# Two row norms of a graph network: GpSimd normalises two of every four blocks of rows beside ScalarE

**Trace summary.** The page is one execution under the profiler, slowest core; times in us unless marked ns, Lnnn a source line. Parts: engine busy times, 40 slices in busy tenths (PEclk is TensorE's granted clock), DMA queues, the critical chain, the costliest instruction groups (busy, mean ns, idle before and its releaser), DMA issues.

```text
span 778.4 us, 17166 instructions
## 1 busy us (share of the span) xinstructions
PE 624.4 (80%) x5018; PEld 499.9 (64%) x5018; DVE 590.6 (76%) x1906; ACT 275.5 (35%) x645; POOL 508.3 (65%) x568
## 2 busy tenths in 40 slices
PE   3434999979899508999999888999999888999871
PEld 2221989969799305777667666677666666677661
DVE  4998779799795888877767777777777777777456
ACT  2045777747673593222212121221211121221205
POOL 2033777767678516777777777777777777777740
PEclk9999999989999858999999999999999999999955
DMA  5014232222221022223222222222222222232212
GB/s 146 0 61 118 79 79 77 76 64 76 62 73 41 0 86 72 66 70 78 64 68 64 67 66 65 67 72 74 65 67 67 65 67 64 67 73 57 69 25 82
DMA packets 37241, 52.53 MB, mean 67 GB/s; under 512 B 11067, under 2 KB 25026, under 8 KB 37218
## 3 DMA queue, kind: packets, MB, share of 16 engines
q0 software_dynamic: 17792, 36.47, 18.3%
q1 hardware_dynamic: 16636, 13.60, 6.0%
q10 hardware_dynamic: 2790, 2.20, 1.1%
HBM read 46.62 MB, written 5.60 MB: 67 GB/s over the span
## 4 chain that ended last, share of the span: by engine, by line
POOL 30%; issue 21%; DVE 19%; PE 16%; DMA 7%; ACT 3%; DVEq 2%; SPq 1%; POOLq 1%; ACTq 0%
POOL keys_room L526 30%; PE z_ps L762 7%; DMA keys_room<-x_dram,idx 6%; DVE keys_room L1061 3%; PE ring_ps L753 3%; PE misc L859 2%; DVE sum L1082 2%; PE ring_ps L886 2%; DVE oh_src L1060 2%; DVE Y L1082 1%; DVE stats L1204 1%; DVE keys_room L1021 1%; PE z_ps L900 1%; DVEq L1082 1%; DVE sum L1154 1%
## 5 line engine op out<-in xcount | busy, mean ns | idle before, releaser
L526 POOL DMA_INDIRECT keys_room<-x_dram,idx x364 | 345.4, 949 | 136.5 <-issue 127.9
L859 PE MATMUL misc<-Xparts,sum 128*128 128x384 bf16 x1300 | 230.9, 329 | 3.1 <-DVE keys_room L1231 3.1
L1222 DVE TENSOR_TENSOR sum<-misc,node_id 128x3200 bf16<-128x3200 f32 x54 | 188.1, 3485 | 15.3 <-PE misc L847 15.3
L859 PEld LDWEIGHTS misc<-Xparts,sum 128*128 128x128 bf16 x1300 | 128.6, 100 | 77.5 <-DVE keys_room L1231 4.2
L683 ACT COPY late<-ring_ps 128x384 f32<-128x384 f32 x104 | 49.8, 479 | 328.8 <-PE ring_ps L886 328.8
L886 PE MATMUL ring_ps<-room,keys_room 128*128 128x96 f32 x832 | 128.6, 283 | 41.6 <-DMA keys_room<-x_dram,idx 41.3
L762 PE MATMUL z_ps<-room,Xparts 128*128 128x216 bf16 x1200 | 153.2, 259 | 10.8 <-DVE Y L1082 10.8
L886 PEld LDWEIGHTS ring_ps<-room,keys_room 128*128 128x128 f32 x832 | 114.7, 194 | 59.8 <-DMA keys_room<-x_dram,idx 53.0
L443 POOL DMA_INDIRECT late<-xs_dram,idx x128 | 122.6, 958 | 43.3 <-issue 38.3
L607 ACT CAST room<-ring_ps 128x300 bf16<-128x300 f32 x288 | 114.4, 412 | 45.3 <-PE ring_ps L753 35.5
L762 PEld LDWEIGHTS z_ps<-room,Xparts 128*128 128x128 bf16 x1200 | 113.4, 99 | 21.9 <-DVE Y L1082 12.0
(11 more groups left out here) (179 smaller groups left out, 487.4 us busy)
## 6 DMA issues: line engine op xcount, KB each, us to landing
types<-in_edge_type_dram SPq DMA_DIRECT2D x111, 64.0 KB
keys_room<-x_dram,idx POOLq DMA_INDIRECT x364, 2.5
late<-xs_dram,idx POOLq DMA_INDIRECT x128
x_dram<-Xs SPq DMA_DIRECT2D x6, 256.0 KB
out_dram<-Y SPq DMA_DIRECT2D x24, 64.0 KB
xs_dram<-Xparts SPq DMA_DIRECT2D x1, 1248.0 KB
xs_dram<-Xparts SPq DMA_DIRECT2D x1, 1056.0 KB
W<-in_L_gnn_weight_dram ACTq DMA_DIRECT2D x1, 512.0 KB, 5.5
```

The lines of the kernel that those rows point to most:

```text
L526: g.indirect_dma_start(G[:, q, :], None, x1_dram[:, :], bass.IndirectOffsetOnAxis(ap=idx[:, b, j:j + 1], axis=0)).then_inc(s_g[q], 16)
L859: last = t.matmul(misc[0][:, 0:3 * D], oh_pick[:, n, h, :], Xparts[:, h, :, :].rearrange("p c f -> p (c f)"), start=(h == 0), stop=(h == H ...
L1222: v.tensor_tensor(oh_pick[:, n, :, :], misc[1][:, n * P:(n + 1) * P].unsqueeze(1).to_broadcast([P, HB, P]), node_id[:, :].unsqueeze(2).to_ ...
```

**Starting point.**

| | before |
|---|---|
| median of 3 runs | 779.77 us (779.12 to 780.6) |
| the profiled execution | 780.56 us, span 778.4 us |
| PE busy | 624.4 us (80%) |
| DVE busy | 590.6 us (76%) |
| POOL busy | 508.3 us (65%) |
| ACT busy | 275.5 us (35%) |
| chain that ended last | POOL 30%, issue 21%, DVE 19%, PE 16%, DMA 7%, ACT 3% |

**Task.**

```python
def _layernorm(x, axis=-1, eps=1e-05):
    m = jnp.mean(x, axis=axis, keepdims=True)
    v = jnp.var(x, axis=axis, keepdims=True)
    return (x - m) / jnp.sqrt(v + eps)

# L0: h = x @ W; sums of h[src] * norm over the edges, + b, relu, batch norm
# L1: sums over the edges of (h[src] @ weight[b]) * coef[:, b] * norm, + bias, relu
x = _layernorm(x + _L0_gnn_ref(x, ...), axis=-1)
x = _layernorm(x + _L1_gnn_ref(x, ...), axis=-1)
```

**Modification.** POOL gets a function `normalise` that writes the third and the fourth block of each whole group with a tensor_scalar (multiply by `rstd`, add `shift`); ACT writes the first two of each group and the single block of the last group. The new semaphores `s_x1b` and `s_outrb` count POOL's blocks, and whoever waited for ACT's count of the blocks now waits for both. In layer 0 POOL's part stands before its wait for the stores, in layer 1 behind its loop.

```diff
@@ sync
-                sp.wait_ge(s_x1, h1)
+                sp.wait_ge(s_x1, h1 // 2)
+                sp.wait_ge(s_x1b, h1 // 2)
...
-            sp.wait_ge(s_x1, HB)
+            sp.wait_ge(s_x1, HB // 2 + 1)
...
-                sp.wait_ge(s_outr, h + 1)
+                if h % 4 < 2:
+                    sp.wait_ge(s_outr, h // 4 * 2 + h % 4 + 1)
+                else:
+                    sp.wait_ge(s_outrb, h // 4 * 2 + h % 4 - 1)
@@ gpsimd
+            def normalise(layer, to, made):
+
+                for q in range(HB // 4):
+                    pool.wait_ge(s_fshift, layer * QH + q + 1)
+                    for h in range(4 * q + 2, 4 * q + 4):
+                        g.tensor_scalar(to[:, h, :], Y[:, h, :], rstd[:, h:h + 1], shift[:, h:h + 1],
+                                        ALU.mult, ALU.add).then_inc(made, 1)
+
+            normalise(0, Xs, s_x1b)
+
...
+            normalise(1, Y, s_outrb)
@@ scalar
-                        for h in range(4 * q - 4, min(4 * q, HB)):
+                        for h in range(4 * q - 4, min(4 * q - 2, HB)):
...
-            act.wait_ge(s_x1, HB)
+            act.wait_ge(s_x1, HB // 2 + 1)
+            act.wait_ge(s_x1b, HB // 2)
@@ vector
-            dve.wait_ge(s_x1, HB)
+            dve.wait_ge(s_x1, HB // 2 + 1)
+            dve.wait_ge(s_x1b, HB // 2)
```

More of the change, by code:

```diff
@@ L256, in gnn_kernel @@
         s_x1 = sem("s_x1")
+        s_x1b = sem("s_x1b")
+        s_outrb = sem("s_outrb")
         s_x1st = sem("s_x1st")
```

**Outcome.** The kernel needs nearly the same time, 0.35% less.

| | before | after |
|---|---|---|
| median | 780.18 us (779.12 to 781.04, 6 runs) | 777.19 us (775.87 to 779.17, 6 runs) |
| ratio to before | | 0.9965, 95% interval 0.9949 to 0.9981 |
| the profiled execution | 780.56 us, span 778.4 us | 777.00 us, span 775.3 us |
| ACT busy | 275.5 us | 266.7 us |
| POOL busy | 508.3 us | 519.2 us |

The kernel became 3.0 us faster; the interval of the ratio says 1.5 to 4.0 us.

A forecast was written before the change was run, and what follows sets the result against it. The prediction took ACT's backlog to set the end of the row norm in both layers: 779.8 - 1.5 (layer 0) - 2.0 (layer 1), about 776.3 us, range 774.8 to 779.0.

The forecast's parts named there:

- 1.5 us from layer 0: Layer 0: row stores and first gather start 1.5 to 2 us earlier, so the loop over the edges starts about 1.5 us earlier.
- The mechanism: Both row norms: ACT's backlog sets the end; giving POOL two of each four blocks ends ACT's last about 2.2 us earlier.
- The rival that layer 0's gain would vanish before the first gather: Layer 0: the gain may vanish before the first gather, which leaves 778 us; no chance of its own given.
- the last stores start about 2 us earlier: Layer 1, end of the row norm: the last output stores start about 2 us earlier, worth 2.0 us of the forecast.
- The slower rival: Both row norms: POOL needs 1.26 us a block, ending each some 3 us later, 786 us; chance of slower 0.09.

**Why the prediction was right in sum and wrong in one of its two terms.**

The forecast was 776.3 us, a gain of 3.5 us: 1.5 us from layer 0, where the gathers and the loop would start earlier, and 2.0 us from layer 1, where the last stores would start earlier. Measured were 777.19 us, 3.0 us below before (1.5 to 4.0). Layer 0 kept its term and layer 1 gave nothing, so it was in part luck that the sum came so near.

**The main cause of the gain is layer 0.** With the change in layer 0 alone the kernel took 778.08 us against 780.18, a gain of 2.1 us (1.2 to 3.0); the interval of its ratio, 0.9962 to 0.9984, holds the 0.9965 of the whole change. The mechanism was the one forecast. POOL's block took 0.448 us (forecast: 0.3 to 0.6), its last one ended 2.7 us before ACT's end of before (forecast: 1.5 to 2), ACT's last block ended 2.27 us sooner after the first shift of the row norm (forecast: 2.2), DVE's subtraction started 1.5 us sooner (1.4) and the first gather 2.0 us (1.5 to 2). The gather follows the landing of the last store of the rows, and half a microsecond of its lead went into the first gather itself, which took 2.21 us instead of 1.75; why it did is not shown. The loop thus started 1.5 us sooner, as forecast: its second gather came 16.6 us after the first shift in all four traces with POOL in layer 0, and 18.1 us after it in the three without. The rival that layer 0's gain would vanish before the first gather (778 us) is out by the same numbers.

**The step that failed is "the last stores start about 2 us earlier" in layer 1.** With the change in layer 1 alone the kernel took 780.52 us against 780.18, ratio 1.0002 (0.9992 to 1.0011): nothing. ACT's last block did end 2.3 us sooner after the first shift, but the last of the 25 output stores was issued 12.1 us after that shift in the kernel before (775.5 against 763.44 us) and 12.1 us after it in the whole change (772.3 against 760.23). SP issues the stores one after another, 0.43 us each and 0.47 us apart, and ACT had delivered the blocks 0.48 us apart. The prediction treated the store as something that starts when its block is done; it was the second engine in the stage, as full as the first.

The Trainium skill, on its page "DMA: Bandwidth & Descriptors", section "Issuing engines are not separate DMA queues", says that issuing from several engines saves only the issue time on the sequencer, which is usually small relative to the DMA itself. For one store the trace agrees: 0.43 us of issue, and then 2.1 us until SP's wait for the last store ended. What counted here was that the issues follow one another: 24 steps of 0.47 us, 11.3 us, lay between the first store and the last.

**Behind the stores stood a second floor.** With the change and the output stored in 12 pairs of blocks and a tail, SP issued its last store 2.1 us sooner after the first shift, and the kernel still took 778.28 us, a ratio of 0.9969 (0.9953 to 0.9985) where 0.993 to 0.994 had been expected. The closing drain of POOL, its last instruction before the barrier at the end of the program, ended 5.33 us after POOL's last block, and SP waited 1.6 us for it. When POOL left its last two blocks of layer 1 to ACT, the time from the first shift to the end fell from 14.3 to 13.5 us, although ACT then ended 0.8 us later; this kernel took 776.65 us against 780.51 (ratio 0.9956, 0.9942 to 0.9969). With the stores in pairs and no POOL in either row norm the kernel took 779.64 us against 780.18 (ratio 0.9993, 0.9983 to 1.0004), and the stretch was 14.5 us. Putting POOL into the last stage of a program brought a tail that the kernel before did not feel: there the drain was over at 763.36, 15 us before the end.

**The slower rival** was that POOL would need 1.26 us a block, as for a comparison of 416 elements, and end each row norm 3 us later (its own 15.1 us, against the 11.4 us after which ACT had ended before, would have made it nearer 4). It needed 0.448 us for its 128 elements, and DVE's groups kept their 1.92 us.

**What stays open.** Whole change and layer 0 alone differ by 0.9 us in their medians, inside the two intervals, and no run found a gain in layer 1 to fill that. The traces show 1.5 us for layer 0; that its two medians gave more, 2.1 and 3.0 us, is not explained, though both intervals reach down to 1.5. Nor did a run show what POOL does in the 5.33 us of its drain; its length after the last instruction was the same whether that was a block of the row norm or, before, a small cast.

**What to carry to other kernels.**

When a stage hands its blocks to a queue one by one, price the queue's own issue time beside the engine's time for a block: 25 stores at 0.47 us were as long as ACT's part, so halving ACT's part shortened nothing by itself; with fewer stores, and with POOL's drain out of the way, the stretch from the first shift to the end went from 15.0 us to 13.5. An engine that joins the last stage of a program brings its closing drain with it; look at the drains' ends, not only at the busy times, and let the engine with the long one finish first. Where one edit is made in two places, time each place alone: here one carried the gain and the other nothing, while the sum looked nearly as forecast. Where single spans vary by a microsecond, as here, count from a mark inside the same stage.

**What the runs showed of the hardware.**

POOL's closing drain ended 5.33 us after its last instruction in all seven traces, the drains of DVE and ACT less than 0.1 us after theirs in the kernel before, and SP's took 7 ns. In the list of waits SP's wait of 1.6 us for it was put down to PE's queue.

A store of one block held SP's queue for 430 ns in the median and one of two blocks, twice the bytes, for 469; single ones started 0.47 us apart when SP did not wait. POOL's multiply and add with a column each, 128 elements a row, took 0.448 us, about what ACT took for the same block where nothing stood ahead of it (0.478 us; 0.40 us each in a row of five).

TensorE's granted clock at the end of the loop differed between two executions of nearly the same work. The table by stretches gives it, before and after (us, busy us and count of PE, PEld, DVE, ACT and POOL, granted clock, DMA share, GB/s); the last line of each is the stretch of the 16 matmuls:

```profile
600.00:700.00 100.00, 89.13 (x640) 67.84 (x640) 72.86 (x137) 20.48 (x47) 75.50 (x80) 1.00 0.27 67
735.00:745.00 10.00, 7.51 (x43) 6.89 (x42) 6.36 (x18) 1.06 (x3) 7.56 (x9) 0.81 0.27 66
...
751.12:754.85 3.73, 3.73 (x16) 3.49 (x16) 0.00 (x0) 0.05 (x1) 0.00 (x0) 0.50 0.02 7
```

```profile
600.00:700.00 100.00, 89.26 (x639) 68.22 (x637) 73.55 (x132) 19.96 (x46) 75.61 (x81) 1.00 0.26 68
735.00:745.00 10.00, 7.40 (x42) 6.91 (x41) 6.75 (x18) 1.05 (x3) 7.56 (x9) 0.78 0.21 59
...
749.28:751.65 2.37, 2.37 (x16) 2.13 (x16) 0.43 (x3) 0.04 (x1) 0.00 (x0) 0.82 0.04 10
```

With PE busy 89% of the time the clock stood at 1.00, which is 2.4 GHz. Near the end of the loop, with PE busy about 75%, its mean was 0.81 and 0.78. The 16 matmuls then ran wholly at 0.50, which is 1.2 GHz, before the change, and partly at 2.4 GHz (mean 0.82) with it, and took 3.73 and 2.37 us.
